# Attention's middle steps on TensorE: a loop with registers written out with fixed addresses

### Which function is being tuned?

```python
xqkv = x @ Wqkv                                  # 16 query heads, 4 key/value heads of 128
xq, xk = apply_rotary_emb(xq), apply_rotary_emb(xk)
scores = jnp.einsum('bqhd,bkhd->bhqk', xq, xk) * scale + causal_add
probs = jax.nn.softmax(scores, axis=-1)
attn = jnp.einsum('bhqk,bkhd->bqhd', probs, xv).reshape(B, S, q_size)
return attn @ Wo
```

### What was edited?

The loop statement on TensorE becomes a Python loop, so that thirteen copies of `att_step` are emitted with `it` as an integer. Each address and each semaphore count in them is then a constant. VectorE, ScalarE and GpSimd keep their `Fori` loops.

```diff
             att_begin()
             att_step(0, prev=False)
             att_step(1)
-            with pe.Fori(2, NKV * B - 1) as it:
+            for it in range(2, NKV * B - 1):
                 att_step(it)
             att_step(NKV * B - 1, following=False)
             att_end()
```

### What does the profiler show before the change?

The page is one execution under the profiler, slowest core; times in us unless marked ns, Lnnn a source line. Parts: engine busy times, 40 slices in busy tenths (PEclk is TensorE's granted clock), DMA queues, the critical chain, the costliest instruction groups (busy, mean ns, idle before and its releaser), DMA issues.

```text
span 1501.4 us, 27845 instructions
## 1 busy us (share of the span) xinstructions
PE 1426.4 (95%) x9088; PEld 754.3 (50%) x9088; DVE 850.4 (57%) x1501; ACT 562.6 (37%) x1159; POOL 523.0 (35%) x422
## 2 busy tenths in 40 slices
PE   6898997999999999999989999999999999998889
PEld 3343443444444444444455566666665666555444
DVE  5778663233332323455667666666666666677683
ACT  4344432222222221222355545445445455444310
POOL 1232220000000000000366676676666666755260
PEclk9999998999999999999999999999999999999999
DMA  6232211100001000122165554554555545555522
GB/s 241 50 78 67 50 28 53 42 21 21 21 23 39 21 21 17 27 62 65 33 122 98 111 112 97 113 109 99 113 106 100 109 93 102 116 115 98 100 65 84
DMA packets 312361, 114.17 MB, mean 76 GB/s; under 512 B 302464, under 2 KB 302464, under 8 KB 312320
## 3 DMA queue, kind: packets, MB, share of 16 engines
q1 hardware_dynamic: 312320, 113.66, 34.3%
HBM read 34.97 MB, written 4.19 MB: 26 GB/s over the span
## 4 chain that ended last, share of the span: by engine, by line
PE 74%; issue 9%; POOL 6%; DVE 5%; ACT 3%; DMA 1%; SPq 1%; POOLq 0%; ACTq 0%; DVEq 0%
PE bank L350 25%; PE bank L352 24%; PE bank L351 24%; POOL p_hl L1288 2%; POOL r_cos L1268 2%; POOL ao_hl L1294 1%; POOL w_l L1274 1%; ACT y_h L668 1%; PE bank L475 1%; DMA stage<-w_in 1%; ACT p_e L755 1%; POOL sig_i L1248 1%; ACT w_h L744 1%; SPq L294 0%; DVE stats L880 0%
## 5 line engine op out<-in xcount | busy, mean ns | idle before, releaser
L350 PE MATMUL bank<-yT_h,w_h 128*128 (+1 forms) x1040 | 399.9, 384 | 24.9 <-DVE u L971 11.5
L351 PE MATMUL bank<-yT_l,w_h 128*128 (+1 forms) x1040 | 399.8, 384 | 0.0
L352 PE MATMUL bank<-yT_h,w_l 128*128 (+1 forms) x1040 | 399.6, 384 | 0.0
L1288 POOL TENSOR_TENSOR p_hl<-p_e,p_hl 128x512 f16<-128x512 f32 (+1 forms) x128 | 177.0, 1404 | 179.5 <-ACT p_hl L764 179.3
L1240 POOL TENSOR_TENSOR rstd<-var,minus_half 128x4 f32<-128x4 f32 x16 | 18.1, 1129 | 535.1 <-DVE var L888 534.9
L350 PEld LDWEIGHTS bank<-yT_h,w_h 128*128 (+1 forms) x1040 | 102.8, 99 | 148.8 <-DVE u L971 13.4
L934 DVE SCALAR_TENSOR_TENSOR x<-bank,x 128x512 f32 (+1 forms) x128 | 88.3, 690 | 140.1 <-PE bank L352 139.6
L352 PEld LDWEIGHTS bank<-yT_h,w_l 128*128 (+1 forms) x1040 | 103.0, 99 | 124.8 <-issue 6.1
L755 ACT ACTIVATE p_e<-bank,sneg 128x512 f32<-128x512 f32 (+3 forms) x256 | 131.3, 524 | 83.1 <-DVE sneg L1050 83.1
L1012 DVE SCALAR_TENSOR_TENSOR gated<-bank,silu_g 128x512 f32<-128x512 f32 x64 | 44.2, 691 | 207.8 <-PE bank L352 207.5
L351 PEld LDWEIGHTS bank<-yT_l,w_h 128*128 (+1 forms) x1040 | 102.7, 99 | 113.2 <-issue 4.9
(11 more groups left out here) (122 smaller groups left out, 2793.0 us busy)
## 6 DMA issues: line engine op xcount, KB each, us to landing
stage<-w_in SPq DMA_DIRECT2D x21, 768.0 KB, 4.5
stage<-w_in SPq DMA_DIRECT2D x20, 640.0 KB, 5.1
x<-x_in SPq DMA_DIRECT2D x3, 1024.0 KB, 8.7
out<-x SPq DMA_DIRECT2D x3, 1024.0 KB, 4.2
pT<-p_hl SPq DMA_TRANSPOSE x128, 3.7
x<-x_in SPq DMA_DIRECT2D x4, 256.0 KB, 3.2
aoT<-ao_hl SPq DMA_TRANSPOSE x64, 3.4
out<-x SPq DMA_DIRECT2D x4, 256.0 KB, 2.1
```

The costliest lines, as they stand in the source:

```text
L350: nc.tensor.matmul(dst, ah, bh, start=first, stop=False)
L351: nc.tensor.matmul(dst, ah, bl, start=False, stop=False)
L352: return nc.tensor.matmul(dst, al, bh, start=False, stop=last)
L1288: nc.gpsimd.tensor_tensor(pair[:, :, 1, :], p_e[:, e + lo:e + hi].rearrange("p (k c) -> p k c", c=P), pair[:, :, 0, :], ALU.subtract).then ...
```

### How fast was the old version?

| | |
|---|---|
| median of 3 runs | 1502.85 us (1502.09 to 1503.35) |
| profiled execution, its own time | 1503.18 us |
| its span | 1501.4 us |
| TensorE matmul (PE) busy | 1426.4 us, 95% |
| VectorE (DVE) busy | 850.4 us, 57% |
| ScalarE (ACT) busy | 562.6 us, 37% |
| GpSimd (POOL) busy | 523.0 us, 35% |
| TensorE's share of the chain that ended last | 74% |

### What did the forecast say?

The prediction took TensorE to bound the kernel where the change acts and counted only the pace of `values`: 1502.85 - 12.9 = 1490 us, with a range from 1485 to 1500 us.

### What happened to the run time?

About level: a run takes 0.44% less time than it did.

The median fell from 1502.09 us (7 runs, 1496.94 to 1506.6) to 1493.95 us (7 runs, 1491.41 to 1497.78). The ratio is 0.9956 with a 95% interval of 0.9939 to 0.9972, so 4.2 to 9.2 us were gained. The profiled execution took 1492.4 us, its span is 1490.6 us.

A forecast was written before the change was run, and what follows sets the result against it.

The forecast's parts named there:

- The pace of `values`: TensorE, `values` in the loop: with fixed addresses thirteen groups of three matmuls take 2.18 us in place of 3.17 us.
- That this returns as 0.99 us in each of 13 steps, since the other engines follow TensorE: Middle steps: each returns 0.99 us, 12.9 us together; the other engines wait for TensorE's semaphores and should move along.
- That long matmuls hide their address work, counted at nothing: TensorE's matmuls of 512 columns in the loop: their address work is hidden already, so nothing was counted for them.
- way to the other side: TensorE's longer stream fetched too late: twelve added copies each wait 3.0 us, 36 us lost, 1526 us; slower: chance 0.15.
- Thirteen equal steps: The 13 middle steps: each was counted with the same return of 0.99 us, 12.9 us together.

### Why was the prediction right in sign and range, and wrong in half of its account?

The main cause of the measured gain: a middle step that nothing disturbs takes 40.27 us in place of 41.12 us, 0.85 us less, because TensorE no longer works out addresses in two places: between the short matmuls of `values`, the projection to the step's value vectors (48 matmuls of 128 columns), and at the output projection, behind the wait for `aoT`, the attention output that a transpose on the DMA queues writes. Of the 11 us that thirteen such steps would be worth, 8.00 us remained in the profiled executions, chiefly because the longer program is fetched in 2.7 blocks of 16 KB a step, and a fetch that falls on the transpose of `aoT`, or on those just ahead of it on the same queue, made it land 0.5 to 1.2 us later. The medians gave 8.1 us, the ratio's interval 4.2 to 9.2 us; 12.9 us were forecast.

**The pace of `values`.** The prediction said that thirteen of its sixteen groups of three matmuls would go from 3.17 to 2.18 us in each middle step. The 2.18 us came out to the hundredth. The 3.17 us was read from the loop's first turn; in the later turns these groups took 3.08 us, so that `values` as a whole went from 3.52 to 2.62 us, 0.90 us less and not 0.99 us.

**That this returns as 0.99 us in each of 13 steps, since the other engines follow TensorE.** This is the step that failed. With the loop kept and only `values` given fixed addresses (which makes it compute other numbers with the same matmuls), the step fell by 0.33 us, from 41.12 to 40.79 us. TensorE arrived at the output projection 0.9 us sooner and found `aoT` not there. The transpose that makes it came only 0.32 us sooner. VectorE's operation on `sneg`, which turns the maxima of the scores into the bias of exp, had moved forward with the rest; now it met GpSimd's operation on `w_l`, the low half of rotated queries or keys, and ended with it, 0.76 us in place of 0.17. With that operation on ScalarE as well, the transpose was issued 13.60 in place of 14.15 us after `values` begins, and the step fell to 40.21 us. In the kernel before, TensorE's own work and this chain ended within 0.1 us of each other at the output projection: in steps 3 to 13 its first matmul started 0.21 to 0.32 us after the matmul ahead of it, where 0.22 us is the pace (timeline of TensorE, kernel before, step 6):

```profile
1005.09 0.38 PE L352 MATMUL bank<-yT_h,w_l 128*128 x1
1005.37 0.39 PE L350 MATMUL bank<-w_h,aoT 128*128 x1
```

So no wait was listed there, and the busy share showed TensorE alone.

**That long matmuls hide their address work, counted at nothing.** True between matmuls, wrong behind a wait. In the loop the output projection's address instructions stand behind the wait for `aoT`, and its first matmul started 0.6 us after the landing; written out it starts 0.09 us after. With fixed addresses there as well, on top of fixed `values`, it was 0.23 us, and the step fell from 40.79 to 40.44 us. The last 0.17 us, down to 40.27 us, go with the start at 0.09 us; no run took them apart. So the two missed effects nearly cancelled. That the total per step came close to the forecast, 0.85 against 0.99 us, is luck: 0.33 us of it came from `values`, the larger part from the output projection.

**The fetch of the longer program.** The prediction's way to the other side had TensorE wait 3.0 us in each added copy for its own program, 1526 us in all. That never happened. The fetch did cost something, elsewhere: in steps 3, 7, 10 and 13 a block of 16 KB was fetched during the transposes ahead of the output projection, and these steps took 0.45 to 1.16 us more than undisturbed ones, 3.25 us together. Waits without work, added to the written-out kernel so that every step is three blocks, settled it: with a fetch on these transposes in every middle step but the last the kernel took 1502.04 us, as much as the loop (1500.76 us beside it), and with the fetches elsewhere in the step 1489.65 us.

**Thirteen equal steps.** Step 14 gained only 0.25 us. TensorE waits there for the other engines and the transpose of `aoT`, 3.3 us before and 4.1 us after. The prediction counted it as a full step.

In sum: 13 x 0.85 = 11.05 us, less 3.25 us for the fetches, less 0.60 us in step 14, plus 0.83 us in step 2, chiefly because a wait of 0.9 us before shrank to 0.3 us, makes 8.03 us by these terms and 8.00 us in the trace. The range held the median of 1493.95 us because its upper part allowed for such losses, not because they were foreseen.

### What carries over to other kernels?

A saving on a busy engine is worth what its next wait lets through: before counting it for every step, measure how much later each semaphore's cause ends than the engine arrives, also where no idle time shows. Address work in registers costs most between short matmuls and directly behind a wait; there fixed addresses pay. Addresses worked out ahead of the wait might do as well; that was not tried. Writing a loop out also adds traffic for the program itself, and where a transfer has no slack, the place at which a block's end falls in the step decides whether that costs nothing or the whole gain.

### What did the runs show that was not expected?

- A single packet of 16 KB on the fetch queue, 0.96 us long, in the middle of the transposes, went with 19 of their packets that took 1.24 to 1.52 us each, where 0.02 us is usual, and the transpose of `aoT` took 4.6 in place of 3.4 us. In the 1.7 us before, 13 to 21 packets were open at a time, so nearly all that were open were held. The Trainium skill says in "DMA: Bandwidth & Descriptors", section "Queues, rings and completion order", that each engine takes turns between its queues packet by packet. By that alone the engine with the fetch would be held up; the trace shows about as many packets held as there are engines. Why they are held together was not tested.
- A VectorE operation on 4 elements per partition took 0.76 us in place of 0.17 us beside one GpSimd operation, and ended when that one did.
- The loop kernel made no fetch for TensorE from 894.7 to 1365.0 us, through eleven turns of the loop: its body stayed in place.
